# Context normalisation in a Perceiver kernel: from GpSimd's tensor_scalar to ScalarE's Identity activations

**Profiler page.** One profiled execution on the slowest core, in us unless ns is written; L12 is line 12 of the kernel. 1 busy time (PEld: TensorE's weight loads), 2 busy tenths in 40 slices (PEclk: granted clock), 3 DMA queues, 4 the chain that ended last, 5 costly groups with the idle time before them and its releaser, 6 DMA issues.

```text
span 1597.4 us, 22902 instructions
## 1 busy us (share of the span) xinstructions
PE 1554.5 (97%) x7926; PEld 1266.8 (79%) x7926; DVE 1367.2 (86%) x2588; ACT 1146.7 (72%) x1482; POOL 708.4 (44%) x708
## 2 busy tenths in 40 slices
PE   6999999999999999999999999999999999999996
PEld 5877787887888778888888878878788788778875
DVE  6888997989989798897989989798897988978785
ACT  4676777767777777777767777777777777777663
POOL 5544434445534555334445334554345544344112
PEclk9999999999999999999999999999999999999998
DMA  3111110111110111110111100111100111000000
GB/s 127 58 38 35 38 35 3 38 36 38 35 39 2 37 38 35 40 34 3 38 36 38 35 15 26 37 38 35 39 16 22 38 35 40 34 3 16 18 1 4
DMA packets 21109, 50.72 MB, mean 32 GB/s; under 512 B 4185, under 2 KB 12674, under 8 KB 20610
## 3 DMA queue, kind: packets, MB, share of 16 engines
q1 hardware_dynamic: 20994, 49.25, 9.2%
HBM read 47.95 MB, written 1.17 MB: 31 GB/s over the span
## 4 chain that ended last, share of the span: by engine, by line
PE 64%; DVE 21%; ACT 8%; issue 6%; DMA 0%; POOL 0%; ACTq 0%; POOLq 0%; DVEq 0%
PE out_ps L1355 23%; PE score_ps L1355 23%; DVE p_lo L978 8%; PE bank_a L1530 4%; ACT p_hi L773 3%; DVE expo L1225 2%; PE bank_b L1411 2%; PE bank_a L1599 2%; DVE xh_lo L1003 1%; PE bank_b L1519 1%; DVE q_lo L1029 1%; DVE xt_lo L997 1%; ACT L896 1%; ACT L836 1%; ACT q_hi L842 1%
## 5 line engine op out<-in xcount | busy, mean ns | idle before, releaser
L896 ACT ACTIVATE expo<-score_ps 128x1024 f32<-128x1024 f32 (+1 forms) x416 | 427.6, 1028 | 263.4 <-PE score_ps L1355 262.4
L978 DVE TENSOR_TENSOR p_lo<-expo,p_hi 128x1024 fp32r<-128x1024 f32 (+1 forms) x416 | 548.3, 1318 | 17.0 <-ACT p_hi L773 16.3
L773 ACT CAST p_hi<-expo 128x1024 fp32r<-128x1024 f32 (+1 forms) x416 | 434.2, 1044 | 48.3 <-DVE expo L1225 37.0
L1225 DVE TENSOR_SCALAR expo<-expo 128x1024 f32<-128x1024 f32 (+1 forms) x416 | 330.9, 795 | 96.3 <-ACT expo L896 96.2
L288 POOL TENSOR_SCALAR ctx<-ctx,neg_mean,rstd 128x127 f32<-128x127 f32 (+1 forms) x416 | 335.9, 820 | 3.5
L1355 PE MATMUL score_ps<-q_hi,xt_hi 128*128 128x512 f32 (+1 forms) x832 | 296.4, 438 | 1.4 <-DVE q_lo L1070 1.4
L1355 PE MATMUL out_ps<-p_hi,xh_hi 128*128 128x512 f32 (+1 forms) x832 | 264.5, 399 | 16.4 <-DVE p_lo L978 9.9
L1355 PE MATMUL score_ps<-q_lo,xt_hi 128*128 128x512 f32 (+1 forms) x832 | 260.3, 394 | 0.0
L1355 PE MATMUL out_ps<-p_lo,xh_hi 128*128 128x512 f32 (+1 forms) x832 | 258.8, 393 | 0.0
L1355 PE MATMUL score_ps<-q_hi,xt_lo 128*128 128x512 f32 (+1 forms) x832 | 258.7, 392 | 0.0
L1355 PE MATMUL out_ps<-p_hi,xh_lo 128*128 128x512 f32 (+1 forms) x832 | 257.8, 391 | 0.0
(11 more groups left out here) (324 smaller groups left out, 1868.5 us busy)
## 6 DMA issues: line engine op xcount, KB each, us to landing
ctx<-in_ctx SPq DMA_DIRECT2D x32, 768.0 KB
shared<-recip_row SPq DMA_DIRECT2D x30, 512.0 KB, 3.5
kept_sb<-in_kept SPq DMA_DIRECT2D x1, 1412.0 KB, 6.1
shared<-in_project SPq DMA_DIRECT2D x1, 1090.0 KB, 5.0
ctx<-in_ctx SPq DMA_DIRECT2D x32, 32.5 KB
xq<-in_x SPq DMA_DIRECT2D x16, 64.0 KB, 4.0
kept_sb<-in_values SPq DMA_DIRECT2D x1, 1024.0 KB, 9.4
res<-in_x SPq DMA_DIRECT2D x16, 64.0 KB, 3.7
```

The source lines that it names most:

```text
L773: nc.scalar.copy(p_hi[i % P_BUFFERS][0:m, :], e_buffer(parity, i)[0:m, :]).then_inc(p_hi_ready, 1)
L896: nc.scalar.activation(e_buffer(it.parity, i)[0:m, :], score_ps[i % 2][0:m, :], ACT.Exp).then_inc(exp_ready, 1)
L978: nc.vector.tensor_tensor(p_lo[k][0:m, :], e_buffer(parity, i)[0:m, :], p_hi[k][0:m, :].bitcast(f32), ALU.subtract).then_inc(p_lo_ready, 1)
L1225: nc.vector.tensor_scalar(e, e, float(np.exp(-CLIP)), float(np.exp(CLIP)), ALU.max, ALU.min).then_inc(clipped, 1)
```

**Old kernel.**

| | us |
|---|---|
| median of 3 runs | 1598.75 (1598.69 to 1600.05) |
| the profiled execution | 1599.22, span 1597.4 |
| TensorE (PE) busy | 1554.5 (97%) |
| VectorE (DVE) busy | 1367.2 (86%) |
| ScalarE (ACT) busy | 1146.7 (72%) |
| GpSimd (POOL) busy | 708.4 (44%) |

**Task.**

```python
def layernorm(x, w, b):
    mu = jnp.mean(x, axis=-1, keepdims=True)
    var = jnp.var(x, axis=-1, keepdims=True)
    return (x - mu) * jax.lax.rsqrt(var + EPS) * w + b
lat = layernorm(latents, ln_l_w, ln_l_b)
ctx = layernorm(context, ln_c_w, ln_c_b)
q = (lat @ Wq).reshape(b, n, H, D).transpose(0, 2, 1, 3)
kv = ctx @ Wkv
...
attn = jnp.einsum('bhnd,bhsd->bhns', q, k) * scale
attn = jax.nn.softmax(jnp.clip(attn, -11.0, 11.0), axis=-1)
out = jnp.einsum('bhns,bhsd->bhnd', attn, v)
```

**Change tried.** GpSimd keeps the power that makes rstd and the memset of the constant column, and makes one small product shift = neg_mean * rstd. The tiles are normalised by ScalarE as Identity(scale * x + bias), with scale rstd and bias shift per token, one slot after the slot in which GpSimd did so, ahead of that slot's other copies and its exponential. The prologue (the first pair) still normalises on GpSimd.

```diff
--- before.py
+++ after.py
@@ -180,6 +180,7 @@
         neg_mean = sb("neg_mean", [128, TILES])
         var_eps = sb("var_eps", [128, TILES])
         rstd = sb("rstd", [128, TILES])
+        shift = sb("shift", [128, TILES])
 
         xq = sb("xq", [128, DIM])
         zf = sb("zf", [128, DIM])
@@ -201,6 +202,7 @@
         stat_step = sem("stat_step")
         stats_ready = sem("stats_ready")
         rstd_ready = sem("rstd_ready")
+        shift_ready = sem("shift_ready")
         norm_ready = sem("norm_ready")
         z_step = sem("z_step")
         z_stats_ready = sem("z_stats_ready")
@@ -288,6 +290,14 @@
                 last = nc.gpsimd.tensor_scalar(ctx[b][0:m, t, 1:DIM], ctx[b][0:m, t, 1:DIM], neg_mean[0:m, t:t + 1],
                                                rstd[0:m, t:t + 1], ALU.add, ALU.mult)
             last.then_inc(norm_ready, 1)
+
+        def scale_and_shift(pool, B, b):
+            pool.wait_ge(stats_ready, B + 1)
+            nc.gpsimd.tensor_tensor(rstd[:, :], var_eps[:, :], neg_half[:, :], ALU.pow).then_inc(rstd_ready, 1)
+            nc.gpsimd.memset(ctx[b][:, :, 0:1], 1.0)
+            pool.wait_ge(rstd_ready, B + 1)
+            settle(pool)
+            nc.gpsimd.tensor_tensor(shift[:, :], neg_mean[:, :], rstd[:, :], ALU.mult).then_inc(shift_ready, 1)
 
         def normalise(pool, B, b, part, first=0):
 
@@ -677,12 +687,12 @@
                             pool.wait_ge(rope_pool_step, 2 * r + 2)
                             pool.wait_ge(rope_dve_step, 2 * r + 1)
                             nc.gpsimd.tensor_tensor(odd, rope[2], rope[3], ALU.add).then_inc(rope_odd_ready, 1)
-                        if it.prep and i in it.norm0:
-                            normalise(pool, 2 * n, 0, it.norm0.index(i))
+                        if it.prep and i == it.norm0[0]:
+                            scale_and_shift(pool, 2 * n, 0)
                         if it.tiles and p < LAST and i == 20:
                             divide_out(2 * p, 0)
-                        if it.prep and i in NORM1:
-                            normalise(pool, 2 * n + 1, 1, NORM1.index(i))
+                        if it.prep and i == NORM1[0]:
+                            scale_and_shift(pool, 2 * n + 1, 1)
 
                 def start():
                     for b in range(2):
@@ -757,6 +767,14 @@
                     n = len(tiles_of(r))
                     nc.scalar.copy(xt_hi[b][:, 4 * r:4 * r + n, :],
                                    ps[:, 0:n * 128].rearrange("p (t n) -> p t n", t=n)).then_inc(xt_hi_ready, 1)
+
+                def normalise_on_act(B, b, part):
+                    act.wait_ge(shift_ready, B - 1)
+                    for t in tiles_of(part):
+                        m = rows(t)
+                        last = nc.scalar.activation(ctx[b][0:m, t, 1:DIM], ctx[b][0:m, t, 1:DIM], ACT.Identity,
+                                                    scale=rstd[0:m, t:t + 1], bias=shift[0:m, t:t + 1])
+                    last.then_inc(norm_ready, 1)
 
                 def high_xh(B, b):
                     act.wait_ge(norm_ready, (B + 1) * ROUNDS)
@@ -819,6 +837,10 @@
                             nc.scalar.copy(wvt[:, 4 * half:4 * half + 4, :], chunks((bank_a, bank_b)[half][:, :])).then_inc(drained, 1)
                     if it.tiles and i == (8 if it.first else 3):
                         high_xh(2 * p + 1, 1)
+                    if it.prep and i - 1 in it.norm0:
+                        normalise_on_act(2 * n, 0, it.norm0.index(i - 1))
+                    if it.prep and i - 1 in NORM1:
+                        normalise_on_act(2 * n + 1, 1, NORM1.index(i - 1))
                     if it.prep and i == 18:
                         high_xh(2 * n, 0)
                     if it.tiles and i - 1 in it.xt1_slots:
```

**Predicted.** TensorE was taken to bound the loop. Losses of 2.5 us (slot 21) and 0.9 us (slot 10), 3.4 us in about 15 periods, 51 us, less some 8 us of VectorE relief, gave 1640 us, range 1612 to 1664.

**Outcome.** The edit cost 6.0% of the run time.

The changed kernel took 1696.74 us (median of 4 runs, 1693.46 to 1698.5) against 1599.4 us: ratio 1.0603, 95% interval 1.0589 to 1.0617. It is 97 us slower; 1640 us, at most 1664, had been forecast.

What follows compares the result with a forecast made beforehand.

Steps and rivals of the forecast that it cites:

- TensorE bounds the loop, so little can be won: Whole loop: TensorE is busy 95.76 of 96.61 us a period, so changes leaving its feed untouched cannot win much.
- the relief of VectorE: Whole loop: VectorE's operations beside GpSimd's normalising are no longer stretched, some 8 us less in total.
- The late shift stalls ScalarE in slot 21: Slot 21: ScalarE waits for GpSimd's shift, its exponential starts 5 us late; 2.5 us a period on TensorE.
- The 2.5 us for slots 21 to 25: Slot 21 and the groups after it: TensorE's estimated loss a period from the late exponential, partly hidden by buffering.
- The term for slot 24: Slot 24, q_hi behind four tiles: the prediction gave this place no separate cost.
- A group of four tiles: ScalarE, each added group of four normalising activations: estimated at 1.1 us.
- the 0.9: Slot 10: q_hi copy behind four tiles delays q_lo, for which the hot transposes wait; 0.9 us more a period.
- The strongest way to the other side: Slot 21's stall swallowed by the exponentials' buffers, VectorE's relief shortens p_lo waits; about 1588 us; faster by over 0.2%: chance 0.10.

**Why the prediction was right in direction and too small.**

**The main cause.** The change made the kernel 97 us slower (1599.4 to 1696.74 us) because ScalarE works in order and two things were put ahead of what TensorE needs next. In slot 21 of the 26 slots of a period it waits for GpSimd's shift before the exponential; with that wait alone taken out (the second batch's tiles got a constant as scale and shift) the kernel took 1643.76 us. In slots 10 and 24 it writes the query part q_hi behind four tiles. VectorE makes the query's remainder q_lo ahead of p_lo, the remainder of the exponentials, so it stands as well; with only q_hi put first the kernel took 1648.87 us. With both edits it took 1595.82 us, and the gains of 53 and 48 us add up. The work itself was not the cause: in that last run ScalarE did all 390 activations and was 81% busy, while TensorE was 98% busy.

**TensorE bounds the loop, so little can be won: right.** With the tiles normalised by no engine the kernel took 1593.44 us, 6.0 us under the kernel before. The prediction had put the relief of VectorE at 8 us; beside GpSimd's normalising a p_lo had taken up to 1.40 us, and the same one took 1.22 us after the change. The relief is too small to matter beside the loss.

**The late shift stalls ScalarE in slot 21: right in mechanism, put too low.** The prediction had the exponential of slot 21 5 us late; it was 5.3 us late, with 5.70 us of idle time before the tiles. It said that the two slots' lead of the scores and the three of the weighting hide a part, leaving 2.5 us a period for all of slots 21 to 25. Set against the kernel before, TensorE fell behind by 3.0 us a period through it; taking the wait out gave back 3.4 us (102.70 to 99.30).

**Slot 24 was left out: the step that failed.** The prediction saw that q_hi would come behind the tiles in slot 10, where TensorE's transposes of the expert choice already waited for q_lo, and did not look for the same order elsewhere. The group in slot 24 stands before a q_hi too. That delayed p_lo by VectorE's order and cost TensorE 1.68 us a period. The 2.5 us for slots 21 to 25 were 4.6 us. The term for slot 24, put at nothing, is the largest part of the 3.2 us a period by which the net forecast (3.4 us less the relief) fell short.

**A group of four tiles: mis-sized.** It was taken as 1.1 us, from an activation out of PSUM that let the next one start after 0.27 us. These, from SBUF to SBUF with scale and bias per token, took 1.55 us to the next start. Slot 10 lost 1.50 us and not 0.9 us; the 0.9 was also less than the 1.1 us of its own group, for no reason given, though TensorE already waited there. The Trainium skill, page "ScalarE: Activation LUTs", section "Rules for kernel authors", budgets about 0.3 us for an ACTIVATE with a bias pointer and 0.83 ns an element. By that a tile of 127 columns is an estimated 0.41 us and four are 1.6 us. This trace's 1.55 us for four is near that, but its parts are not: one tile, with a pointer for the scale as well, took 0.49 us, and the four overlapped (1.64 us in all).

**The sum.** Forecast: 3.4 us in each of 15 periods, less 8. Measured: 6.1 us in most periods, 92 us in 15, with VectorE's relief already in it. The forecast had no term for TensorE's clock: in four periods it fell from 1.00 to 0.50 behind the wait in slot 10, and 32 matmuls took 5.46 instead of 3.84 us, 6.5 us in all in the profiled execution. Taking both causes away gives back 6.5 us a period (102.70 to 96.20), 0.4 us more than was lost, which is the relief.

**The strongest way to the other side** was that buffers swallow the stall and the time falls to about 1588 us. They swallowed part of it: 5.3 us of lateness became about 3 us for TensorE. The chain of waits of the changed kernel, from 813.94 us on, shows the path (start, us, what):

```profile
813.94 3.73 DMA shared<-recip_row
...
817.74 3.28 POOL o_t L666 x2
821.02 2.85 POOL rstd L296
...
824.02 0.23 POOL shift L300
...
824.67 1.24 ACT ctx L775 x3
825.91 0.91 ACT expo L918
826.82 0.94 ACT p_hi L791
827.76 1.54 ACT ctx L775 x4
829.31 0.91 ACT expo L918
...
835.99 0.48 ACT q_hi L864
...
836.49 0.69 DVE q_lo L1051
837.18 1.13 DVE p_lo L1000
```

A DMA transfer, GpSimd's division and its power, on which no exponential had hung, have become part of the path that feeds TensorE: GpSimd had 0% of the chain that ended last in the kernel before, and has 6%.

**No tables were reloaded.** Identity stands between exponentials without a table load (824.27 to 825.82 us), whereas in the same period the change to Gelu and back took two loads of 1.28 us:

```profile
769.30 1.28 ACT L858 ACT_TABLE_LOAD   x1
...
771.25 1.28 ACT L918 ACT_TABLE_LOAD   x1
```

The Trainium skill, the page named above, section "Table sets: the hidden batching unit", says that identity is in every set; the trace agrees, with no load at the tiles.

**What to carry to other kernels.**

Before work moves to an engine with idle time, list for each of its new places what the engine has to wait for there and which of its later products another engine waits for: an in-order engine hands a wait on to everything behind it, whoever needs it. Check every place of a repeated pattern, also the second hop (here VectorE stood at q_lo with its p_lo input ready). As many activations were worth +97 us or -3.6 us by one wait and one order. The -3.6 us were measured with a constant as the second batch's scale and shift; a kernel with the right ones and no wait in slot 21 was not measured.

**What the runs showed that was not expected.**

The two causes did not overlap, although the wait in slot 21 and the late q_hi in slot 24 act on the same engines: 53 and 48 us alone, 101 us together. And ScalarE, with one 128x127 activation at 0.49 us against a mean of 0.82 us on GpSimd (median 0.46), could carry as many tiles at 81% busy without TensorE seeing it. With both edits the period was 96.20 us, and 96.22 us with no tiles normalised.
